# Selections a group ahead, gathers tied to sums, and the attention's turned selection made by ScalarE

## The chip, the cores and the metric

One core of a Trainium2 chip runs the whole program. The time is what the device takes from the first to the last instruction, in microseconds (us). TensorE (PE; its weight loads are PEld), VectorE (DVE), ScalarE (ACT), GpSimd (POOL) and SyncE (SP) each work through their own instructions in order and wait for each other by semaphores. Loads and stores are issued by SP, gathers by indirect DMA are issued by POOL, and all of them run on the core's 16 DMA engines.

## The reference

A graph of 12500 nodes and 212500 edges, the edges sorted by their target node. First a convolution over the edges, then an attention over the same edges; both sum over the edges of each target.

```
# convolution: per edge, weights from a small network times the source node's row, summed by target
h = silu(edge_scalars @ fc_w1 / sqrt(8)) * 1.679
w = h @ fc_w2 / sqrt(64)
agg = segment_sum(mids(w, y[src], edge_attr), dst)
x = layernorm(x + mix(x, agg))
# attention: 8 heads of 32 columns
xp = (x @ lin_w).reshape(N, 8, 32)
alpha = leaky(a_i[dst] + a_j[src], 0.2)
ex = exp(alpha - segment_max(alpha, dst)[dst])
out = segment_sum(xp[src] * ex, dst) / segment_sum(ex, dst)
x = layernorm(x + x + elu(layernorm(out) * ln_w + ln_b))
```

## The kernel before, in words

The program runs in phases: a projection of the nodes, the convolution (`convolve_in_order`, tiles named `sub_`), a phase over nodes that ends it, and the attention (`attend_in_order`, tiles named `ord_`). Everything is float32; a matmul of this type shows as two instructions in the profile.

**Convolution.** 139 groups of 12 tiles, a tile being 128 edges. For each tile POOL gathers the source rows into `xg` (L883). TensorE makes the weights of a pair of tiles (`weigh`, L913), VectorE multiplies weights and rows (`products`, L1086 and L1091) into one of 12 places of `mids`, and TensorE sums them by target through a selection matrix (`add_up`, L933). `mids_done` counts tiles multiplied, `agg_done` tiles summed. The gathers run ahead by LEAD: before the even tile k of group g, POOL waits (L882) until `mids_done` has reached 12 g + k - 6, with LEAD = 8. The sums of a group are stored by SP.

**Attention.** 119 groups of 14 tiles. The targets of a group lie in a window of 128 nodes. Four buffers (TURN) hold the edges' meta data, the gathered rows `xg` (256 features and 8 attention values per edge) and the selection `sel`. `sel` says for each edge (partition) which row of the window it belongs to; `sel_t` is the same turned over, window rows on the partitions and edges along them.

While group g is summed, group g+1 is prepared. In a step of group g, each engine has a fixed order, written out by hand:

- VectorE: `prepare(g+1)` (target minus window start, `rel`, L2248; where targets change, L2250; the selection, L2258; marks), then four parts of `weigh(g)` (rows times probabilities, L2431). Between them: `find_ends`, `chain` and `maxima` of g+1 (scans for the running maximum within a target, L2275 to L2312), the norm of group g-1 (`denominators` to `norm`), `fall` and `scale_carry` (L2410, L2418: what the previous window hands on), and at the end `logits(g+1)` (L2318 to L2331), `elu` and `add_x` of g-1 (L2397, L2404).
- TensorE: the 14 sums of group g (`add_up`, L2074, two instructions a tile), and strewn among them for g+1: 14 transposes of `sel` against the identity into PSUM (`turn_over`, L2022, in four quarters ahead of tiles 0, 3, 4 and 6), the turned ends of the scans (`turn_ends`, L2045, L2046, ahead of tile 2), the chains (L2053, ahead of tile 7), and the spread (L2033, ahead of tile 8): 14 small matmuls of `sel_t` with the window's attention values `ai`. `hand_on` (L2063, L2065, ahead of tile 4) takes out the row that the previous window hands on. A matmul with the carried row (L2117) ends the group.
- ScalarE: copy of the sums of g-1 (`copy_out`, L2154), `take_own(g+1)` (L2131, needs all gathered rows of g+1), four copies of the turned quarters from PSUM into `sel_t` (`turn_out`, L2140), `shrink` (L2199), the roots and powers of the norm (with a table load before each of L2160 and L2168), the result, and two exponentials (`exponent`, L2148, L2149).
- POOL: 14 gathers of a group (L2006), each pair waiting until the same pair of tiles four groups back has been summed; first of all the group's meta data must be there (`meta_in`, L2001).
- SP, in this order for a group: meta data (L1943) and `ai` (L1946) of a group, once `below_done` says that the group four back is past its logits; the node rows `x_rows` of the group four back (L1953), read by `add_x`; then the store of a finished group.

Of the kernel before, what the change touches and what calls it, by code (L numbers as in the profile page):

```python
# [24 lines left out]
P = 128  # L25
# [731 lines left out]
def convolve_in_order(nc, io, c, y, sums):  # L757
# [9 lines left out]
    LEAD = 8  # L767
    with Phase(nc, "sub") as ph:
# [41 lines left out]
        with nc.Block() as block:  # L810
# [56 lines left out]
            def _(pool):  # L867
# [4 lines left out]
                def turn(i):  # L872
                    for b in range(SUB_TURN):
# [957 lines left out]
def attend_in_order(nc, io, c, xpa, att, x1, out_dram):  # L1831
# [7 lines left out]
    QUARTS = math.ceil(TILES / 4)  # L1839
    PARTS = ((0, 4), (4, 8), (8, 11), (11, 14))  # L1840
    with Phase(nc, "ord") as ph:
# [4 lines left out]

        xg = ph.sb("xg", [P, TURN, TILES, WIDE])
# [4 lines left out]
        row_no = ph.sb("row_no", [P, 1])  # L1852
        step_f = ph.sb("step_f", [P, GROUPS])
# [38 lines left out]
        psum_s = ph.ps("s", [WINDOW, 4, P])  # L1892
# [10 lines left out]
        rel_done, sel_done, turned = ph.sem("rel_done"), ph.sem("sel_done"), ph.sem("turned")  # L1903
        turned_copied, ai_done = ph.sem("turned_copied"), ph.sem("ai_done")
# [27 lines left out]
        with nc.Block() as block:  # L1932
            @block.sync
            def _(sp):
# [57 lines left out]
            def _(pool):  # L1992
# [3 lines left out]
                def turn(i):  # L1996
                    for b in range(TURN):
# [3 lines left out]
                        wait_alone(pool, meta_in[b], 32 * (i + 1))  # L2001
# [12 lines left out]
            def _(pe):  # L2014
                def turn_over(g, b, q, first):

                    if q == 0:
                        wait_alone(pe, sel_done, g + 1)
                    if not (first and q == 0):
                        wait_alone(pe, turned_copied, QUARTS * g + q)  # L2020
                    for k in range(4 * q, min(TILES, 4 * q + 4)):
                        last_mm = nc.tensor.transpose(psum_s[:, k % 4], sel[:, b, k], c["ident"][:])  # L2022
                    last_mm.then_inc(turned, 1)
# [45 lines left out]
                def add_up(g, b, i, k):  # L2069

                    for k0, k1 in PARTS:
                        if k == k0:
                            pe.wait_ge(msg_done, TILES * g + k1)
# [5 lines left out]
                def turn(i):  # L2079
                    if type(i) is int and i == 0:  # L2080
# [3 lines left out]
                        for q in range(QUARTS):  # L2084
                            turn_over(0, 0, q, True)
# [4 lines left out]
                    for b in range(TURN):  # L2090
# [722 lines left out]
```

## Time and profile before

| | us |
|---|---|
| median of 3 runs | 4847.49 (4829.67 to 4847.52) |
| profiled execution | 4843.25 |
| its span, first to last instruction | 4840.8 |

| engine | busy us | share of the span |
|---|---|---|
| PE | 4389.1 | 91% |
| PEld | 2680.1 | 55% |
| DVE | 3591.7 | 74% |
| ACT | 1438.5 | 30% |
| POOL | 3310.9 | 68% |

Mean granted TensorE clock: 0.908 of full speed (1.00 is 2.4 GHz, 0.50 is 1.2 GHz). Matmuls are pipelined and their ends are modelled, so a busy PE isn't PE at its peak. The time that an engine spends on issuing, on branches and on semaphores doesn't count as busy; a POOL that issues gathers without a pause therefore shows about three quarters. A wait is put down to what released it last.

### The profile page before, as it was taken

To read this page: it belongs to the slowest core of one execution; us is meant where nothing else is said; L and a number is where in the kernel's file an instruction comes from. 1 tells how busy PE (TensorE), PEld (TensorE's weight loads), DVE (VectorE), ACT (ScalarE), POOL (GpSimd) and SP (SyncE) were. 2 spreads that over 40 slices of the span, in tenths; PEclk is the share of its full clock that TensorE was granted. 3 is DMA by queue.
4 is the path that set the end of the run, shared out by engine and by line. 5 is a ranking of instruction groups with operands and counts; after the bars stand their busy time and mean duration, and the time that the engine had idled before them with its cause. 6 is when DMAs were issued, how large, how long until landed. Compare 5 with 4: busy or idle time off the path is not lost. (4 is left out here: it accounts for less than half of the span.)

```text
span 4840.8 us, 104323 instructions
## 1 busy us (share of the span) xinstructions
PE 4389.1 (91%) x30960; PEld 2680.1 (55%) x30960; DVE 3591.7 (74%) x10563; ACT 1438.5 (30%) x3129; POOL 3310.9 (68%) x3481
## 2 busy tenths in 40 slices
PE   5999999999999999997996889899889898888887
PEld 4333333333333333335995666676666666666665
DVE  8777777777777777774444888888888888888887
ACT  4111111111111111112442444343434343444444
POOL 2777777777777777774325777777777777777772
PEclk9999999999999999998997888888888888888887
DMA  6444444444444444445763444444444444444441
GB/s 247 131 130 131 130 131 131 129 132 131 129 131 129 131 130 131 131 131 195 268 244 119 123 123 123 123 121 118 118 116 116 118 117 119 116 119 118 117 118 53
DMA packets 372837, 649.74 MB, mean 134 GB/s; under 512 B 122996, under 2 KB 242854, under 8 KB 372760
## 3 DMA queue, kind: packets, MB, share of 16 engines
q0 software_dynamic: 168896, 476.85, 34.4%
q1 hardware_dynamic: 203864, 171.98, 11.7%
q8 instruction: 33, 0.54, 0.0%
q14 instruction: 44, 0.36, 0.0%
HBM read 546.87 MB, written 101.68 MB: 134 GB/s over the span
## 5 line engine op out<-in xcount | busy, mean ns | idle before, releaser
L2006 POOL DMA_INDIRECT ord_xg<-xpa_rows,ord_meta x1666 | 1600.0, 960 | 585.5 <-issue 430.1
L883 POOL DMA_INDIRECT sub_xg<-y_rows,sub_meta x1668 | 1597.1, 957 | 524.2 <-issue 436.4
L2074 PE MATMUL ord_a<-ord_xg,ord_sel 128*128 128x264 f32 x3332 | 1174.0, 487 | 65.5 <-DVE ord_xg L2431 65.5
L933 PE MATMUL sub_a<-sub_mids,sub_sel 128*32 128x128 f32 (+1 forms) x13344 | 1010.1, 311 | 104.4 <-DVE sub_mids L1091 102.8
L2074 PEld LDWEIGHTS ord_a<-ord_xg,ord_sel 128*128 128x128 f32 x3332 | 724.2, 239 | 220.9 <-DVE ord_xg L2431 94.4
L1091 DVE TENSOR_TENSOR sub_mids<-sub_w,sub_xg 128x384 f32<-128x384 f32 x1668 | 841.9, 545 | 0.0
L1086 DVE TENSOR_TENSOR sub_mids<-sub_w,sub_xg 128x256 f32<-128x256 f32 x834 | 348.2, 418 | 578.5 <-DMA sub_xg<-y_rows,sub_meta 449.3
L1000 ACT ACTIVATE sub_agg_s<-sub_a 128x256 f32<-128x256 f32 x556 | 213.7, 384 | 1749.2 <-PE sub_a L947 1743.7
L933 PEld LDWEIGHTS sub_a<-sub_mids,sub_sel 128*32 128x32 f32 x13344 | 311.5, 108 | 676.3 <-issue 352.8
L913 PE MATMUL sub_w<-sub_fc,sub_ht 64*128 64x256 f32 x3336 | 588.9, 430 | 0.3 <-DVE sub_mids L1091 0.3
L2431 DVE TENSOR_TENSOR ord_xg<-ord_xg,ord_prob 128x1024 f32<-128x1024 f32 x476 | 510.1, 1072 | 0.0
L1071 DVE SCALAR_TENSOR_TENSOR sub_sel<-sub_dve,sub_rel,sub_meta 128x128 f32<-128x128 f32 x1668 | 498.0, 339 | 0.0
L2140 ACT ACTIVATE ord_sel_t<-ord_s 128x512 f32<-128x512 f32 x476 | 258.8, 544 | 777.3 <-PE ord_s L2022 777.0
L2022 PE MATMUL ord_s<-ident,ord_sel 128*128 128x128 f32 x1666 | 309.5, 310 | 180.1 <-DVE ord_sel L2258 126.6
L2033 PEld LDWEIGHTS ord_i<-ord_ai,ord_sel_t 128*128 128x128 f32 x3332 | 431.9, 208 | 7.8
L913 PEld LDWEIGHTS sub_w<-sub_fc,sub_ht 64*128 64x128 f32 x3336 | 252.8, 186 | 324.4 <-issue 321.4
L2033 PE MATMUL ord_i<-ord_ai,ord_sel_t 128*128 128x8 f32 x3332 | 420.9, 266 | 0.0
L2022 PEld LDWEIGHTS ord_s<-ident,ord_sel 128*128 128x128 f32 x1666 | 224.9, 159 | 312.7 <-issue 286.3
L947 PE MATMUL sub_a<-sub_agg_s,sub_hand_col 128*128 128x256 f32 x1110 | 391.6, 435 | 0.0
L947 PEld LDWEIGHTS sub_a<-sub_agg_s,sub_hand_col 128*128 128x128 f32 x1110 | 166.4, 189 | 231.4 <-issue 176.2
L900 PE MATMUL sub_h<-sub_es,sub_fc 128*128 128x384 f32 x556 | 240.8, 515 | 24.2 <-DMA sub_fc<-in_fc_w_dram 23.6
L2258 DVE TENSOR_TENSOR ord_sel<-ord_rel,ord_dve 128x1792 f32<-128x1792 f32 x119 | 240.5, 2021 | 5.6 <-issue 0.4
(189 smaller groups left out, 4298.8 us busy)
## 6 DMA issues: line engine op xcount, KB each, us to landing
sub_sum_rows<-sub_agg_s SPq DMA_DIRECT2D x139, 256.0 KB
sub_xg<-y_rows,sub_meta POOLq DMA_INDIRECT x1668
ord_xg<-xpa_rows,ord_meta POOLq DMA_INDIRECT x1666
ord_x_rows<-x_rows SPq DMA_DIRECT2D x119, 128.0 KB, 2.1
out_dram<-ord_res SPq DMA_DIRECT2D x119, 128.0 KB
xpa_rows<-mid_proj SPq DMA_DIRECT2D x14, 924.0 KB, 5.6
lin_xt<-in_x_t_dram SPq DMA_DIRECT2D x14, 896.0 KB, 12.1
y_rows<-lin_yb SPq DMA_DIRECT2D x14, 896.0 KB, 11.1
```

The source lines that it names most:

```text
L883: nc.gpsimd.indirect_dma_start(xg[:, b, k], None, y, bass.IndirectOffsetOnAxis(ids[:, b, 0, k:k + 1], 0))\
L913: mm = nc.tensor.matmul(psum_w[:, 2 * (u % 2) + h, 0:4 * MUL], ht[part, b, u], fc2[part], start=True, stop=True, skip_group_check=True)
L933: mm = nc.tensor.matmul(a[ROWS * m:ROWS * (m + 1), 0:w].rearrange("p (q f) -> p q f", f=MUL), sel[:, b, k, m], of, start=(j == 0), stop=False,
L947: nc.tensor.matmul(psum_a[s % 2][:, 0:4 * MUL], hand_col[:, b, s], agg_s[:, b if s > 0 else (b - 1) % SUB_TURN, (s - 1) % GROUP_SUBS], sta ...
L1071: a = nc.vector.scalar_tensor_tensor(out=sel[:, b, k], in0=ramp.unsqueeze(1).to_broadcast(shape), scalar=rel[:, b, k:k + 1], in1=ea[:, b, ...
L1086: nc.vector.tensor_tensor(mids[:, d:d + 2, 0::7], w[:, :, 0:2], xg[:, b, 2 * u:2 * u + 2, 0:MUL].unsqueeze(2).to_broadcast([P, 2, 2, MUL]) ...
L1091: a = nc.vector.tensor_tensor(mids[:, d + h, 1:7].rearrange("p (q c) f -> p q c f", q=2), w[:, h, 2:4].unsqueeze(2).to_broadcast(shape), x ...
L2006: nc.gpsimd.indirect_dma_start(xg[:, b, k], None, xpa, bass.IndirectOffsetOnAxis(ids[:, b, k:k + 1], 0))\
L2022: last_mm = nc.tensor.transpose(psum_s[:, k % 4], sel[:, b, k], c["ident"][:])
L2033: last_mm = nc.tensor.matmul(psum_i[:, k * HEADS:(k + 1) * HEADS], sel_t[:, k], ai[:, b], start=True, stop=True, skip_group_check=True)
L2074: mm = nc.tensor.matmul(psum_a[b % 2][:, 0:WIDE], sel[:, b, k], xg[:, b, k], start=(k == 0), stop=(k == TILES - 1 and not has(i, b, -1)), ...
L2431: nc.vector.tensor_tensor(x, x, prob[:, k0:k1].unsqueeze(3).to_broadcast([P, k1 - k0, HEADS, HEAD_DIM]), ALU.mult).then_inc(msg_done, k1 - k0)
```

## The change

It has three parts.

- Convolution: LEAD becomes 10, and the gather of the even tile k of group g waits until `agg_done` (tiles summed by TensorE), not `mids_done` (tiles multiplied by VectorE), has reached 12 g + k - 8.
- Attention, `sel`: VectorE makes it in a function of its own, `select`, two groups ahead of the sums instead of one. It stands behind the last part of `weigh(g)`, ahead of `logits(g+1)`.
- Attention, `sel_t`: the transposes and the four copies are gone, with their PSUM tile. SP loads the group's 1792 target numbers onto every partition (`targets`, 7 KB on each of 128, from one line of DRAM), counted on `meta_in`, and ScalarE makes `sel_t` from them in two passes: the absolute value of target minus (window start + row), then relu(1 - that), which is 1 where the two agree and 0 elsewhere.

TensorE's `hand_on` moves from tile 4 to tile 2, ahead of `turn_ends`.

```diff
-    LEAD = 8
+    LEAD = 10
...
-                                wait_alone(pool, mids_done, SUB_TILES * g + k - LEAD + 2)
+                                wait_alone(pool, agg_done, SUB_TILES * g + k - LEAD + 2)
...
+        targets = ph.sb("targets", [WINDOW, TURN, TILES * P], I32)
...
                     sp.dma_start(meta[:, b], io["att_meta"][bass.ds(g, 1)].rearrange("o p k -> (o p) k"))\
                         .then_inc(meta_in[b], 16)
+                    sp.dma_start(targets[:, b], io["targets"][bass.ds(g, 1), :].to_broadcast([WINDOW, TILES * P]))\
+                        .then_inc(meta_in[b], 16)
                     at = start_of(g)
                     sp.dma_start(ai[:, b], att[bass.ds(at, WINDOW), HEADS:2 * HEADS]).then_inc(meta_in[b], 16)
...
-                        wait_alone(pool, meta_in[b], 32 * (i + 1))
+                        wait_alone(pool, meta_in[b], 48 * (i + 1))
...
                 def spread(g, b, i, half, first):
-                    pe.wait_ge(turned_copied, QUARTS * g + 2 * half + 2)
                     if half == 0:
-                        pe.wait_ge(meta_in[b], 32 * (i + 1))
+                        pe.wait_ge(sel_t_done, g + 1)
+                        pe.wait_ge(meta_in[b], 48 * (i + 1))
...
                         for k in range(TILES):
+                            if k == 2 and has(i, b, -1):
+                                hand_on(g, b, not has(i, b, -2))
                             if k == 2 and more:
                                 turn_ends(g + 1, False)
-                            if k in (0, 3, 4, 6) and more:
-                                turn_over(g + 1, after, (0, 3, 4, 6).index(k), False)
-                            if k == 4 and has(i, b, -1):
-                                hand_on(g, b, not has(i, b, -2))
...
+                def select_t(g, b, i, first):
+                    act.wait_ge(meta_in[b], 48 * (i + 1))
+                    if not first:
+                        act.wait_ge(ai_done, g)
+                    flat = sel_t[:].rearrange("w k p -> w (k p)")
+                    nc.scalar.activation(flat, targets[:, b], ACT.Abs, bias=below_row[:, bass.ds(g, 1)])\
+                        .then_inc(apart, 1)
+                    act.wait_ge(apart, g + 1)
+                    nc.scalar.activation(flat, flat, ACT.Relu, scale=-1.0, bias=one[:]).then_inc(sel_t_done, 1)
...
                             take_own(g + 1, after, after_i, False)
-                            for q in range(QUARTS):
-                                turn_out(g + 1, q, False)
+                            select_t(g + 1, after, after_i, False)
...
                         weigh(g, b, 3)
+                        if has(i, b, 2):
+                            select(g + 2, (b + 2) % TURN, i + (b + 2) // TURN, not has(i, b, 2 - TURN))
                         if more:
                             logits(g + 1, after, False)
```

On TensorE, one step in the steady loop of the attention, from the end of a group (L2117) through the first half of the next, as it stood before (`ord_s` is the PSUM tile of the transposes, `ord_m` that of the turned ends and chains, `ord_a` the sums):

```order
L2117 MATMUL ord_a<-ord_carry,ord_first_row 128x264
L2022 MATMUL ord_s<-ident,ord_sel 128x128 x4
L2074 MATMUL ord_a<-ord_xg,ord_sel 128x264 x2
L2045 MATMUL ord_m<-ident,ord_ahead 8x128
L2046 MATMUL ord_m<-ident,ord_broken 8x128
L2045 MATMUL ord_m<-ident,ord_back 8x128
L2046 MATMUL ord_m<-ident,ord_broken 8x128
L2074 MATMUL ord_a<-ord_xg,ord_sel 128x264
L2022 MATMUL ord_s<-ident,ord_sel 128x128 x4
L2074 MATMUL ord_a<-ord_xg,ord_sel 128x264
L2022 MATMUL ord_s<-ident,ord_sel 128x128 x4
L2063 MATMUL ord_hand_row<-ord_agg_s,ord_hand_col 1x264
```

And the same place now, with the lines of the changed kernel (L2109 for the matmul that ends a group, L2057 for the hand row, L2039 for the ends, L2047 for the chains):

```order
L2109 MATMUL ord_a<-ord_carry,ord_first_row 128x264
L2070 MATMUL ord_a<-ord_xg,ord_sel 128x264 x2
L2057 MATMUL ord_hand_row<-ord_agg_s,ord_hand_col 1x264
L2059 MATMUL ord_hand_row<-ord_tops,ident 1x8
L2039 MATMUL ord_m<-ident,ord_ahead 8x128
L2040 MATMUL ord_m<-ident,ord_broken 8x128
L2039 MATMUL ord_m<-ident,ord_back 8x128
L2040 MATMUL ord_m<-ident,ord_broken 8x128
L2070 MATMUL ord_a<-ord_xg,ord_sel 128x264 x5
L2047 MATMUL ord_m<-ident,ord_chain_f 128x8
L2047 MATMUL ord_m<-ident,ord_chain_b 128x8
L2070 MATMUL ord_a<-ord_xg,ord_sel 128x264
```

The transposes (L2022) are gone from between the sums, and the hand row stands after two sums, ahead of the end turns.

On VectorE, the end of one step and the start of the next before (`ord_below` is the last of the logits, L2397 to L2368 are the norm of the group before, `ord_rel` opens the next step):

```order
L2331 TENSOR_TENSOR ord_below<-ord_leaky 128x112
L2397 SCALAR_TENSOR_TENSOR ord_a<-ord_a,ord_power 128x256
L2404 SCALAR_TENSOR_TENSOR ord_pre<-ord_x_rows,ord_a 128x256
L2363 BN_STATS ord_stats<-ord_pre 128x6
L2368 BN_AGGR ord_mean_var<-ord_stats 128x2
L2248 TENSOR_SCALAR ord_rel<-ord_meta,start_b 128x14
L2250 TENSOR_TENSOR ord_change<-ord_meta 128x28
L2253 MEMSET ord_own 128x8
L2258 TENSOR_TENSOR ord_sel<-ord_rel,ord_dve 128x1792
L2262 TENSOR_REDUCE ord_any_change<-ord_change 128x2
```

And now, from right behind the last part of `weigh` on (`ord_raw` to `ord_below` are the logits):

```order
L2248 TENSOR_SCALAR ord_rel<-ord_meta,start_b 128x14
L2254 TENSOR_TENSOR ord_sel<-ord_rel,ord_dve 128x1792
L2322 TENSOR_TENSOR ord_raw<-ord_i,ord_xg 128x14x8
L2323 TENSOR_TENSOR ord_raw<-ord_i,ord_best 128x14x8
L2328 SCALAR_TENSOR_TENSOR ord_leaky<-ord_raw 128x224
L2334 COPY ord_tops<-ord_leaky 128x16
L2335 TENSOR_TENSOR ord_below<-ord_leaky 128x112
L2401 SCALAR_TENSOR_TENSOR ord_a<-ord_a,ord_power 128x256
L2408 SCALAR_TENSOR_TENSOR ord_pre<-ord_x_rows,ord_a 128x256
L2367 BN_STATS ord_stats<-ord_pre 128x6
L2372 BN_AGGR ord_mean_var<-ord_stats 128x2
L2261 TENSOR_TENSOR ord_change<-ord_meta 128x28
```

`ord_rel` and `ord_sel` have moved from the start of a step to the end of the step before, ahead of the logits; what opens a step now is the comparison of targets (L2261).

On ScalarE, between the copy of the attention values of g+1 (L2131, now L2123) and the exponential of the handed-on maximum (L2199, now L2193), before:

```order
L2131 ACTIVATE ord_own<-ord_xg 128x8x14
L2140 ACTIVATE ord_sel_t<-ord_s 128x512 x3
L2140 ACTIVATE ord_sel_t<-ord_s 128x256
L2199 ACTIVATE ord_shrink<-ord_drop 1x8
L2160 ACT_TABLE_LOAD
L2160 ACTIVATE ord_std<-ord_mean_var,ln_eps_col 128x2
```

and now:

```order
L2123 ACTIVATE ord_own<-ord_xg 128x8x14
L2133 ACTIVATE ord_sel_t<-ord_targets,ord_below_row 128x1792
L2136 ACTIVATE ord_sel_t<-ord_sel_t,ord_one 128x1792
L2193 ACTIVATE ord_shrink<-ord_drop 1x8
L2155 ACT_TABLE_LOAD
L2155 ACTIVATE ord_std<-ord_mean_var,ln_eps_col 128x2
```

Four copies from PSUM (`ord_s`) have become two passes over a whole group in SBUF; the table loads (one ahead of the root, one ahead of the power) stand where they stood.

## Rows read from the trace of the kernel before

**Rows 1.** The view of one line, L883: its gathers, and their waits.

```profile
L883 POOL DMA_INDIRECT sub_xg<-y_rows,sub_meta x1668: 952/957/1107, 99.4 to 2215.2; - x186
...
  DVE sub_mids L1091: 83.2, 254
```

**Rows 2.** The view of one line, L2154: one copy a group.

```profile
L2154 ACT ACTIVATE ord_agg_s<-ord_a x119: 391/391/395, 2634.5 to 4819.7; 128x264 f32<-128x264 f32 x119
```

**Rows 3.** By stretch: PE, PEld, DVE, ACT, POOL busy (count), clock, DMA, GB/s.

```profile
2700.00:3000.00 300.00, 267.90 (x1323) 202.22 (x1323) 246.10 (x726) 120.87 (x240) 227.51 (x238) 0.83 0.45 123
3300.00:3600.00 300.00, 271.84 (x1320) 205.03 (x1320) 246.38 (x727) 122.66 (x244) 216.28 (x226) 0.82 0.43 117
```

**Rows 4.** Waits of the attention, 2700 to 4700 us: total, times, longest.

```profile
DVE ord_drop L2410 <- PE ord_hand_row L2065: 151.6, 107, 2.5
...
PE ord_s L2022 <- DVE ord_sel L2258: 112.5, 56, 2.8
```

**Rows 5.** Timeline: start, length, engine, line, tiles, [idle before <- releaser].

```profile
3600.97 0.33 SPq L1943 DMA_DIRECT2D ord_meta<-in_att_meta_dram  x1
...
3601.46 0.23 DVE L2248 TENSOR_SCALAR ord_rel<-ord_meta,start_b 128x14 f32<-128x14 int32 x1
...
3605.61 1.16 PE L2074 MATMUL ord_a<-ord_xg,ord_sel 128*128 128x264 f32 x4 [0.61 <-DVE ord_xg L2431]
...
3608.26 0.40 DVE L2294 COPY ord_broken_t<-ord_m 8x256 f32<-8x256 f32 x1
...
3610.10 0.15 DVE L2410 TENSOR_TENSOR ord_drop<-ord_hand_row,ord_tops 1x8 f32<-1x8 f32 x1 [0.62 <-PE ord_hand_row L2065]
...
3611.91 0.41 DVE L2418 TENSOR_TENSOR ord_carry<-ord_hand_row,ord_shrink 1x256 f32<-1x256 f32 x1 [0.42 <-ACT ord_shrink L2199]
...
3615.74 0.27 DVE L2318 TENSOR_TENSOR ord_raw<-ord_i,ord_xg 128x112 f32<-128x112 f32 x1 [0.28 <-PE ord_i L2033]
...
3617.54 0.42 DVE L2404 SCALAR_TENSOR_TENSOR ord_pre<-ord_x_rows,ord_a 128x256 f32<-128x256 f32 x1
...
3618.67 0.23 DVE L2248 TENSOR_SCALAR ord_rel<-ord_meta,start_b 128x14 f32<-128x14 int32 x1
...
3621.51 1.09 PE L2022 MATMUL ord_s<-ident,ord_sel 128*128 128x128 f32 x4 [2.40 <-DVE ord_sel L2258]
...
3622.92 2.13 PE L2074 MATMUL ord_a<-ord_xg,ord_sel 128*128 128x264 f32 x4 [0.33 <-DVE ord_xg L2431]
```

**Rows 6.** By stretch, TensorE: busy (count), granted clock, DMA share, GB/s.

```profile
3604.00:3620.00 16.00, 14.17 (x84) 1.00 0.45 124
3621.00:3627.00 6.00, 5.17 (x16) 0.50 0.45 127
```

**Rows 7.** Timeline of the convolution, TensorE and POOL.

```profile
1208.02 1.07 PE L933 MATMUL sub_a<-sub_mids,sub_sel 128*32 128x128 f32 x16
...
1210.63 0.96 POOL L883 DMA_INDIRECT sub_xg<-y_rows,sub_meta  x1 [0.30 <-issue]
...
1224.36 0.64 PE L933 MATMUL sub_a<-sub_mids,sub_sel 128*32 128x128 f32 x8
...
1228.71 0.95 POOL L883 DMA_INDIRECT sub_xg<-y_rows,sub_meta  x1 [0.72 <-DVE sub_mids L1091]
```

**Rows 8.** Groups of instructions by line and shape, 2700 to 4700 us.

```profile
L2022 PE MATMUL ord_s<-ident,ord_sel 128*128 128x128 f32 x1498 | 276.9, 309 | 143.8 <-DVE ord_sel L2258 112.5 <-ACT ord_sel_t L2140 30.2 <-issue 0.3
...
L2258 DVE TENSOR_TENSOR ord_sel<-ord_rel,ord_dve 128x1792 f32<-128x1792 f32 x108 | 218.3, 2021 | 5.4 <-issue 0.4
...
L2140 ACT ACTIVATE ord_sel_t<-ord_s 128x512 f32<-128x512 f32 x321 | 191.7, 597 | 570.4 <-PE ord_s L2022 570.3
...
L2140 ACT ACTIVATE ord_sel_t<-ord_s 128x256 f32<-128x256 f32 x107 | 41.1, 384 | 136.8 <-PE ord_s L2022 136.8
```

**Rows 9.** DMA issues: queue, count, KB each, median us to landing.

```profile
ord_x_rows<-x_rows SPq DMA_DIRECT2D x119, 128.0 KB, 2.1
...
lin_xt<-in_x_t_dram SPq DMA_DIRECT2D x14, 896.0 KB, 12.1
```

More of the change, by code:

```diff
@@ L1852, in attend_in_order @@
         row_no = ph.sb("row_no", [P, 1])
+        below_row = ph.sb("below_row", [P, GROUPS])
+        one = ph.sb("one", [P, 1])
         step_f = ph.sb("step_f", [P, GROUPS])
@@ L2014, in _ @@
             def _(pe):
[L2015 to L2023, printed above, removed]
                 def spread(g, b, i, half, first):
-                    pe.wait_ge(turned_copied, QUARTS * g + 2 * half + 2)
                     if half == 0:
-                        pe.wait_ge(meta_in[b], 32 * (i + 1))
+                        pe.wait_ge(sel_t_done, g + 1)
+                        pe.wait_ge(meta_in[b], 48 * (i + 1))
                         if not first:
@@ L2132, in take_own @@
                                          ACT.Copy).then_inc(own_done, 1)
-                def turn_out(g, q, first):
-                    act.wait_ge(turned, QUARTS * g + q + 1)
-                    if q == 0 and not first:
+                def select_t(g, b, i, first):
+                    act.wait_ge(meta_in[b], 48 * (i + 1))
+                    if not first:
                         act.wait_ge(ai_done, g)
-                    size = min(4, TILES - 4 * q)
-                    nc.scalar.activation(sel_t[:, 4 * q:4 * q + size], psum_s[:, 0:size], ACT.Copy)\
-                        .then_inc(turned_copied, 1)
+                    flat = sel_t[:].rearrange("w k p -> w (k p)")
[3 more added lines that the diff above has]
+                    nc.scalar.activation(flat, flat, ACT.Relu, scale=-1.0, bias=one[:]).then_inc(sel_t_done, 1)
                 def exponent(g, b, first):
@@ L2179, in turn @@
                     if type(i) is int and i == 0:
-                        act.wait_ge(set_up, 2)
+                        act.wait_ge(set_up, 11)
+                        act.wait_ge(lowered, 2)
                         take_own(0, 0, 0, True)
-                        for q in range(QUARTS):
-                            turn_out(0, q, True)
+                        select_t(0, 0, 0, True)
                         exponent(0, 0, True)
@@ L2234, in _ @@
                     .then_inc(set_up, 1)
-                dve.wait_ge(set_up, 10)
+                nc.vector.memset(one[:], 1.0).then_inc(set_up, 1)
+                nc.vector.tensor_scalar(below_row[:], c["start_b"][:], -1.0, None, ALU.mult).then_inc(lowered, 1)
+                dve.wait_ge(lowered, 1)
+                nc.vector.tensor_scalar(below_row[:], below_row[:], row_no[:], None, ALU.subtract).then_inc(lowered, 1)
+                dve.wait_ge(set_up, 11)
                 def norm_weights():
@@ L2243, in norm_weights, with select @@
                     dve.wait_ge(ln_made, 2)
-                def prepare(g, b, i, first):
-                    dve.wait_ge(meta_in[b], 32 * (i + 1))
+                def select(g, b, i, first):
+                    dve.wait_ge(meta_in[b], 48 * (i + 1))
+                    if not is_pair(g, 0):
+                        dve.wait_ge(sel_done, g)
                     nc.vector.tensor_scalar(rel[:], ids[:, b, TILES:2 * TILES], c["start_b"][:, bass.ds(g, 1)],
                                             None, ALU.subtract).then_inc(rel_done, 1)
-                    nc.vector.tensor_tensor(
-                        change[:], ids[:, b, TILES:2 * TILES].unsqueeze(1).to_broadcast([P, 2, TILES]), near[:, b],
-                        ALU.not_equal).then_inc(changes, 1)
-                    nc.vector.memset(own[:, :, 0], NEG)
                     dve.wait_ge(rel_done, g + 1)
@@ L2260, in prepare @@
                                             ALU.is_equal).then_inc(sel_done, 1)
+                def prepare(g, b, i):
+                    dve.wait_ge(meta_in[b], 48 * (i + 1))
+                    nc.vector.tensor_tensor(
+                        change[:], ids[:, b, TILES:2 * TILES].unsqueeze(1).to_broadcast([P, 2, TILES]), near[:, b],
+                        ALU.not_equal).then_inc(changes, 1)
+                    nc.vector.memset(own[:, :, 0], NEG)
                     dve.wait_ge(changes, g + 1)
@@ L2436, in turn @@
                     if type(i) is int and i == 0:
-                        prepare(0, 0, 0, True)
+                        select(0, 0, 0, True)
+                        prepare(0, 0, 0)
+                        select(1, 1, 0, True)
                         norm_weights()
@@ L2450, in turn @@
                         if more:
-                            prepare(g + 1, after, after_i, not has(i, b, 1 - TURN))
+                            prepare(g + 1, after, after_i)
                         weigh(g, b, 0)
```

11 lines of the change are left out of this document (5 added, 6 removed).

## The prediction

> **What bounds the kernel now.** The convolution's gathers run from 99.4 to 2215.2 us [rows 1], the attention's sums from 2634.5 to 4819.7 [rows 2]. I read each of the two for what sets its pace, then one step of the attention instruction by instruction.
>
> In the convolution the gathers on POOL set the pace. Their view shows 1668 of them, starts 99.4 to 2215.2, so 1.269 us from one to the next [rows 1]. A gather lasts 0.957 [rows 1]; in a stretch of the attention where POOL hardly waits there are 238 in 300 us, 1.2605 each [rows 3], so the next follows no sooner than 0.30 later. So POOL stands still for no more than 1667 x (1.269 - 1.2605) = 14 us. The wait that this change replaces is booked with 83.2 us in 254 times; at 0.30 each, 76 of those are the ordinary interval, which leaves 7.
>
> In the attention the copies of the sums (L2154, one per group) run from 2634.5 to 4819.7, 118 steps [rows 2]: 18.52 us a step. POOL's floor is 14 x 1.2605 = 17.65. It runs at that floor early (238 gathers in 300 us) and is held back later (226), because gathers may be four groups ahead of the sums and then have to wait for them [rows 3]. So the step of 18.52 belongs to VectorE and TensorE, and the gathers lie 0.87 below it.
>
> The waits there: TensorE for the selection (56 times 2.0 us, every second step), VectorE for the handed-on row (107 times, 1.4 us) [rows 4]. The timeline of one step shows how they join. From one L2248 to the next 17.21 us pass, in which VectorE stands still 0.62 for the hand row, 0.42 for ScalarE's shrink and 0.28 for the spread: it has 15.9 us of work of its own [rows 5]. The next step opens with TensorE idle for 2.40 us (the transposes of L2022 wait for L2258), and four sum matmuls then take 2.13 us instead of 1.16 [rows 5]. The granted clock says why: 1.00 (2.4 GHz) before, 0.50 (1.2 GHz) after the idle stretch [rows 6]. So the idle time at a step's start is paid twice, in itself and in a slow TensorE behind it, which makes the next step longer, the gap after it vanish, and the pattern alternate.
>
> **The convolution's gathers (LEAD, agg_done).** Before, gather pair m waits for the products of pair m-4; now for the sums of pair m-5. Sums come later than products when rows are there, earlier when VectorE waits for rows. Over 30 us I matched them by counting pairs. Pair 0 of a group is gathered at 1210.63; the sums that it would now wait for are the first half of the 16 matmuls from 1208.02, over by 1208.6: 2.0 us to spare, the least of nine pairs. The one gather that really waited (1228.71, after 0.72) would have found its sums done at 1225.0 [rows 7]. So no new wait, and 7 to 14 us of old ones go: I take 9.
>
> **TensorE loses the transposes.** 14 a group: 1498 of them at 309 ns, 276.9 us in 107 steps, 2.6 us a step [rows 8], plus their waits for L2258 (112.5 us, 1.05 a step [rows 4]). The hand row moves from tile 4 to tile 2, ahead of the end turns.
>
> **ScalarE loses four copies and gets two passes.** The copies cost 3 x 0.597 + 0.384 = 2.18 us [rows 8]. From 256 to 512 elements the cost grows by 0.213, 0.83 ns an element, so one pass over 1792 elements is 0.384 + 1536 x 0.83 ns = 1.66; two, with the wait between, some 3.5. Net +1.3 us a step. They stand behind take_own and ahead of shrink: with copy_out at about -1.5 us of a step they end at about 3, in a step with late sums at 6.7; shrink is wanted at 6.5 and the spread at about 8 or later. They are covered as long as a pass stays below some 2.5 us; ScalarE's integer input has no row here, and at twice the price (7 us) shrink and the spread would come 1 to 3 us late.
>
> **VectorE keeps its work but in another order.** L2248 and L2258 (0.23 + 2.02 [rows 5, 8]) go from ahead of the first products to behind the last ones, before logits. Alone, the subtraction no longer hides beside other work: +0.2, so 16.1 us of own work. The first products then end 4.15 - 2.25 = 1.9 us into a step (sums start 4.15 after L2248 before [rows 5]).
>
> A step at 2.4 GHz: two sums take 1.16, hand row and end turns right behind them are eight small matmuls at 0.29 or less, so the ends are turned by about 4.5. VectorE asked for them at 6.80 into a step (L2294) and for the hand row at 8.02 [rows 5]; 2.25 earlier and 0.2 later that is 4.75 and 6.0: both are there. The spread was wanted 9.85 us after the first sum and came 0.28 late; now it is wanted 13.2 - 1.9 = 11.3 after it, with 2.6 us of transposes out of its way. None of the three waits is left: 16.1.
>
> A step that opens at 1.2 GHz: two sums cost 0.97 more [rows 5], hand row and end turns by the same ratio about as much again; less the 0.25 to spare the ends come some 1.6 us late, and if the low clock lasts into the next sums the chains add 0.5. 17.7 to 18.2. A step behind late sums opens without a gap and at 2.4 GHz, but its copy_out and take_own are late by a little over 1 us: about 17.3.
>
> The gap at a step's start ended with the selection, 2.5 us into the step; now it ends with the first products at 1.9, but 2.25 us of select have gone in ahead of the step: 2.40 + 2.25 - 0.6, about 4 us. So I expect the low clock at the start of most steps: on average near 18, just above POOL's 17.65. I take 17.95: (18.52 - 17.95) x 118 = 67 us gained.
>
> The Trainium skill speaks against this part: "TensorE: Matmul & The Clock Gate", section "Why this matters for your kernels", asks to keep matmul bursts free of idle gaps, as the engine otherwise falls back to the low clock. The trace agrees (0.50 after the gap of 2.40), and by that rule a change that only empties TensorE gives part of its gain back; it is the first rival below.
>
> **The targets' transfer.** 128 x 7 KB, 917 KB a group, from SP between meta and ai. The nearest loads are 896 KB in 12.1 us to landing and 128 KB in 2.1 [rows 9]; between them I take 9, nearer to the one of its size. Three things are behind it. The gathers of that group wait for it (48 instead of 32), but they run groups ahead and POOL's floor does not change; only at the attention's start does it stand on the path: 0 to 12 us, I take 5. The gathers share the engines with it, again hidden by the lead. And x_rows is queued behind it, and read at 3617.54. The targets would go out shortly after meta (3600.97 [rows 5]), 16 us ahead of that; with a step 0.6 shorter and x_rows behind them they may take some 14.5 us before VectorE waits.
>
> The Trainium skill's "DMA: Bandwidth & Descriptors", section "Measured (HBM→SBUF, 128 partitions, SWDGE, issued from GpSimd)", has 6.15 us for 1 MB, which makes an estimate of 5.5 for the targets; by it the start would cost 2 us less and the third rival fall away. No row shows a transfer of one line to all partitions.
>
> **Sum.** 67 + 9 - 5 = 71 us off the profiled execution's 4843.25: 4772. (The median shown is 4847.49, 0.1% above that; 0.5%, 24 us, is about what a measurement of this kernel tells from no change.) Ends: 17.65 and 14 and 0 give 4843 - 103 - 14 = 4726; 18.3, 0 and 12 give 4843 - 26 + 12 = 4829.
>
> **Rivals.**
> 1. The clock eats it. If 1.2 GHz lasts in every step until the chains are spread, the ends are 1.6 us late, and five sums at 0.48 more each make the carries 2.1 late on top: 16.1 + 3.7 = 19.8. But then TensorE is left with hardly a gap and rises again, so something in between: about 18.5, that is 4843 - 9 + 5, near 4838. For it: a longer gap than before at the very place where the clock falls. Against: the transposes leave, and the step at 2.4 GHz has 1.5 us to spare below POOL's floor.
> 2. POOL binds fully: steps of 17.65, 4735 or a little below. For it: VectorE's 16.1. Against: the start at 1.2 GHz in each step.
> 3. Slower: the targets arrive late for x_rows. From 14.5 us on, each further us is a us a step, 118 in all; from about 15.1 the kernel is slower than before, at 17 us it is near 4772 + 295 = 5067. For it: 12.1 us for a transfer of this size in a stretch with other traffic, and all 128 rows read the same 7 KB. Against: 2.4 us to spare, and here the DMA engines are busy 0.43 to 0.45 of the time [rows 3].
> 4. The sums' wait stalls the convolution's gathers: POOL has no slack, so 1 us a group would be 139 us, 4911. It decides only if sums fall 2 us further behind. And the change may do nothing there, since the gathers hardly waited: that is 9 us less.
>
> **Chances.** Forecast 0.62 (its own range 4745 to 4815), POOL's floor 0.08, clock 0.19, targets 0.08, stalled gathers 0.03. Faster by over 0.5% (below 4819): forecast nearly whole, floor, a quarter of the clock's: 0.74. Within 0.5%: 0.12, from the clock's case. Slower: 0.08 + 0.03 + 0.03 of the clock's: 0.14. The range 4728 to 4840 takes in the floor and most of the clock's case and leaves out the slower ones.
>
> **What would show it.** L2154's counterpart every 17.7 to 18.2 us; no wait of TensorE for the selection, VectorE's wait for the hand row gone (151.6 us to under 20); the two ScalarE passes at 1.6 to 1.8 us each; sums at both clock levels still; gathers in the convolution at 1.26 us with no wait for sums; the targets landing within 14 us and no wait of L2408 (the sum with x) for a transfer. Wrong would be: the same 18.5 a step with more time at 0.50, a wait at x_rows, or a wait of shrink for its pass.

## The result, and the profile after

The changed kernel takes 4725.65 us (median of 8 runs, 4722.89 to 4727.66), the kernel before beside it 4839.22: a ratio of 0.9764, 95% interval 0.9753 to 0.9774. That is 114 us less, where 71 were forecast, and 2.4 us below the range's lower end. The profiled execution took 4737.33 us, with a span of 4735.1.

The page's fourth part, the chain of work that ended last, by engine and then by line:

```profile
PE 11%; POOL 11%; DVE 10%; issue 7%; DMA 4%; ACT 1%; POOLq 0%; DVEq 0%; SPq 0%; ACTq 0%
POOL ord_xg L2010 11%; PE ord_a L2070 8%; DMA ord_xg<-xpa_rows,ord_meta 4%; DVE ord_xg L2435 3%; PE ord_i L2027 1%; PE ord_hand_row L2057 1%; DVE ord_ahead L2279 1%; PE ord_m L2039 1%; PE ord_m L2040 1%; DVE ord_stats L2367 0%; DVE ord_pre L2408 0%; DVE ord_best L2279 0%; DVE ord_dve L2268 0%; DVE ord_a L2382 0%; DVE ord_leaky L2328 0%
```

The attention's gathers (L2010) and the landing of their rows head the list. The chain was followed back over less than half of the span (the engines' shares add up to 44%), so it says who, not how much.

The copies of the attention's sums, one a group, answer to [rows 2]:

```profile
L2149 ACT ACTIVATE ord_agg_s<-ord_a x119: 370/391/392, 2637.6 to 4714.4; 128x264 f32<-128x264 f32 x119
```

2076.8 us in 118 steps are 17.60 a step, against 18.52: 108.4 us, more than the whole difference of the two spans (105.7). All else together cost 2.7 in this execution.

Two stretches of the attention, columns as in [rows 3]:

```profile
2700.00:3000.00 300.00, 251.94 (x1156) 185.19 (x1155) 257.58 (x764) 154.37 (x221) 227.70 (x238) 0.80 0.58 176
3300.00:3600.00 300.00, 251.47 (x1152) 183.46 (x1151) 257.24 (x763) 155.02 (x221) 227.47 (x238) 0.80 0.59 176
```

POOL now issues 238 gathers in both, where before the later one had 226. 238 is its full rate (1.2605 us from one to the next, 17.65 us for a group of 14). The granted clock fell from 0.82 to 0.80 and the DMA share rose from 0.43 to 0.59, and neither stopped it. POOL busy for 76% looks as if it had a quarter to spare. Its waits show that it has none (2700 to 4700 us; total, times, longest):

```profile
POOL ord_xg L2010 <- issue: 447.2, 1466, 0.3
...
ACT ord_own L2123 <- DMA ord_xg<-xpa_rows,ord_meta: 314.6, 94, 5.6
PE ord_a L2070 <- DVE ord_xg L2435: 285.4, 107, 4.7
...
DVE ord_ahead L2279 <- ACT ord_own L2123: 146.6, 79, 4.2
...
POOL ord_xg L2010 <- PE ord_a L2070: 32.9, 108, 0.3
DVE ord_broken_t L2298 <- PE ord_m L2040: 22.7, 24, 1.4
```

No interval of POOL is longer than 0.3. Downstream everybody waits for its rows: ScalarE for the landing, VectorE for ScalarE's copy of them. The two waits of [rows 4] are gone. TensorE's idle stretches remain (285.4 us, as long as 4.7), now for the first products.

ScalarE's two passes (busy, mean ns), and the convolution's gathers with the wait that they have now, to compare with [rows 1]:

```profile
L2136 ACT ACTIVATE ord_sel_t<-ord_sel_t,ord_one 128x1792 f32<-128x1792 f32 x113 | 202.1, 1789 | 3.7
L2133 ACT ACTIVATE ord_sel_t<-ord_targets,ord_below_row 128x1792 f32<-128x1792 int32 x113 | 200.5, 1774 | 0.0
```

```profile
L883 POOL DMA_INDIRECT sub_xg<-y_rows,sub_meta x1668: 952/957/1108, 99.2 to 2213.5; - x186
...
  PE sub_a L933: 70.0, 204
```

In this execution the convolution's gathers gained no more than 1.5 us, and the wait for products became a wait for sums.

### The profile page after: what moved, and what is told of

The parts are those of the page before. It is cut to its first block and busy times, and to the rows that moved or that the text cites. A ratio compares the mean times of both kernels' runs of the same rounds, so it can differ in the third digit from the quotient of the medians.

```text
span 4735.1 us, 99916 instructions
## 1 busy us (share of the span) xinstructions
PE 4165.2 (88%) x29294; PEld 2477.8 (52%) x29294; DVE 3578.2 (76%) x10566; ACT 1623.8 (34%) x2891; POOL 3308.3 (70%) x3481
## 5 line engine op out<-in xcount | busy, mean ns | idle before, releaser
L883 POOL DMA_INDIRECT sub_xg<-y_rows,sub_meta x1668 | 1597.0, 957 | 522.8 <-issue 448.2
L2010 POOL DMA_INDIRECT ord_xg<-xpa_rows,ord_meta x1666 | 1597.3, 959 | 513.6 <-issue 473.7
L2070 PE MATMUL ord_a<-ord_xg,ord_sel 128*128 128x264 f32 x3332 | 1128.3, 492 | 299.1 <-DVE ord_xg L2435 298.8
L2070 PEld LDWEIGHTS ord_a<-ord_xg,ord_sel 128*128 128x128 f32 x3332 | 767.0, 244 | 511.4 <-DVE ord_xg L2435 338.5
L2027 PEld LDWEIGHTS ord_i<-ord_ai,ord_sel_t 128*128 128x128 f32 x3332 | 405.7, 198 | 9.8 <-ACT ord_sel_t L2136 2.1
L2027 PE MATMUL ord_i<-ord_ai,ord_sel_t 128*128 128x8 f32 x3332 | 394.6, 258 | 1.6 <-ACT ord_sel_t L2136 1.6
L1248 POOL DMA_INDIRECT mid_rows<-sub_sum_rows,node_row x98 | 93.8, 957 | 205.2 <-PE mid_s L1314 155.4
L2279 DVE TENSOR_TENSOR_SCAN ord_ahead<-ord_dve,ord_own 128x128 f32<-128x128 f32 x238 | 100.4, 422 | 177.0 <-ACT ord_own L2123 159.5
L2136 ACT ACTIVATE ord_sel_t<-ord_sel_t,ord_one 128x1792 f32<-128x1792 f32 x119 | 212.9, 1789 | 3.9
```

The source lines that it names most:

```text
L883: nc.gpsimd.indirect_dma_start(xg[:, b, k], None, y, bass.IndirectOffsetOnAxis(ids[:, b, 0, k:k + 1], 0))\
L2010: nc.gpsimd.indirect_dma_start(xg[:, b, k], None, xpa, bass.IndirectOffsetOnAxis(ids[:, b, k:k + 1], 0))\
L2027: last_mm = nc.tensor.matmul(psum_i[:, k * HEADS:(k + 1) * HEADS], sel_t[:, k], ai[:, b], start=True, stop=True, skip_group_check=True)
L2070: mm = nc.tensor.matmul(psum_a[b % 2][:, 0:WIDE], sel[:, b, k], xg[:, b, k], start=(k == 0), stop=(k == TILES - 1 and not has(i, b, -1)), ...
```

## The experiments

Call the step that VectorE and TensorE would take if POOL never held them back their own step, and the 17.65 us that POOL needs for a group's gathers its floor. The theory after the first look: the own step fell well below the floor, and POOL's gathers now set the pace. Rivals: their own step is 17.6 and POOL is only as slow by chance; or the rows' transfers, more now with the targets beside them, set it. Ratios are to the kernel before, run on the same chip, with a 95% interval.

### Fewer gathers, before and after

Two of a group's 14 gathers are left out from the fifth group on, so POOL's floor is 15.1 us a step and no longer binds.

```diff
-                        for k in range(TILES):
+                        for k in range(TILES - 2 if has(i, b, -TURN) else TILES):
```

> The kernel before, with the attention's last two gathers of each group left out from the fifth group on (12 of 14; the sums then take old rows for two tiles, so the output is another). POOL's floor falls from 17.65 to 15.1 us a step. If VectorE and TensorE set the pace of the kernel before, it keeps its 18.5 us a step and the time stays within 10 us. If POOL held it back in a good part of its steps, the step falls towards VectorE's work of 16.1 and the time by 100 us or more.

> The changed kernel with the same two gathers of a group left out from the fifth group on (the output is another). Theory: POOL's gathers alone set the changed kernel's 17.6 us a step, so without them the step falls to what VectorE and TensorE take, which is between 16.1 and 17.3 us: 40 to 175 us less than the changed kernel, middle 95. Rival 1: VectorE and TensorE themselves take 17.6 now, and POOL only happens to be as slow: the time stays within 10 us. Rival 2, the prediction's own working: their step is 17.95, and the time stays too.

Before: 4831.18 us, 0.9987 (0.9978 to 0.9996). After: 4658.10, 0.9622 (0.9607 to 0.9636). The copies' rows of the two, first before, then after:

```profile
L2154 ACT ACTIVATE ord_agg_s<-ord_a x119: 390/390/392, 2629.7 to 4808.3; 128x264 f32<-128x264 f32 x119
```

```profile
L2149 ACT ACTIVATE ord_agg_s<-ord_a x119: 370/371/391, 2629.9 to 4636.1; 128x264 f32<-128x264 f32 x119
```

18.46 and 17.00 us a step. So the kernel before ran at its own step, and the changed one does not: its own step is 1.46 shorter, worth 172 us in 118 steps, and POOL's floor holds back 0.60 of it, 71 us by the steps and 68 by the medians. Both rivals of a step of 17.6 or 17.95 of its own fall.

### Each part alone

`select_only` is the kernel before with the selection made two groups ahead (the transposes stay); `turned_only` the changed kernel with the selection put back ahead of the first products, so it keeps ScalarE's passes, the earlier hand row and the convolution's part, which `select_only` does not have. Each was run with all gathers and, as `_12`, with 12 of 14.

```diff
 select_only, against before:
-                            prepare(g + 1, after, after_i, not has(i, b, 1 - TURN))
+                            prepare(g + 1, after, after_i)
...
                         weigh(g, b, 3)
+                        if has(i, b, 2):
+                            select(g + 2, (b + 2) % TURN, i + (b + 2) // TURN, not has(i, b, 2 - TURN))
 turned_only, against after: the same lines the other way round
```

> The kernel before with one part of the change alone: VectorE makes the selection two groups ahead, behind the last products; the transposes, the four copies, the hand row ahead of tile 4 and the convolution stay as they were. Theory: TensorE's 14 transposes (2.6 us a step) and the wait of the ends and the hand row behind them were the larger part of what made the step 18.5, so this part alone leaves the step near 18.0 and brings about 60 us. Rival: the idle stretch at a step's start and the low clock behind it were the larger part; the transposes, whose selection is now ready, fill that stretch, the step falls to POOL's 17.65 and the time to about 4735.

> The changed kernel with the selection put back to one group ahead, ahead of the first products; ScalarE still makes the turned selection from the targets, the transposes are gone, the hand row stands ahead of tile 2. Theory: without the transposes the ends and the hand row come early enough wherever the selection is made, so the step falls to POOL's 17.65 and the time is within 10 us of the changed kernel. Rival: with the first products 2.25 us later into a step and the idle stretch of TensorE no shorter, the step stays near 18.2, some 60 us above the changed kernel.

> The selection made two groups ahead as the only change, with two gathers of a group left out from the fifth group on (the output is another), so that POOL's floor is 15.1 us a step and the step is that of VectorE and TensorE. With all gathers it took 17.7 us a step and ended 14 us behind the other variants. Theory: its own step is 17.3 to 17.7, longer than the changed kernel's 17.06, because the transposes and the late hand row are still there: 4690 to 4740. Rival: the ready transposes keep TensorE at 2.4 GHz at the start of a step, and the step falls below 17.06, to 4655 or less.

> The changed kernel with the selection put back ahead of the first products, and two gathers of a group left out from the fifth group on (the output is another), so that the step is that of VectorE and TensorE. The other part alone left that step at 17.65. Theory: without the transposes the ends come in time, and the first products 2.25 us later into a step leave TensorE the same idle stretch as in the changed kernel, so the step is near 17.1 and the time 4650 to 4675: the ScalarE part alone makes the whole change of the step. Rival: both parts are needed, the step is near 17.5 and the time 4700 or more.

| | all gathers, us | ratio | 12 of 14, us | ratio | own step, us |
|---|---|---|---|---|---|
| before | 4839.22 | 1 | 4831.18 | 0.9987 | 18.46 |
| select_only | 4741.33 | 0.9789 (0.9767 to 0.9811) | 4734.76 | 0.9782 (0.9768 to 0.9797) | 17.64 |
| turned_only | 4727.93 | 0.9759 (0.9738 to 0.9780) | 4697.76 | 0.9707 (0.9692 to 0.9721) | 17.37 |
| changed | 4725.65 | 0.9764 (0.9753 to 0.9774) | 4658.10 | 0.9622 (0.9607 to 0.9636) | 17.00 |

The own step is from the first to the last copy of the 12-gather kernels:

```profile
L2154 ACT ACTIVATE ord_agg_s<-ord_a x119: 369/391/396, 2631.0 to 4713.1; 128x264 f32<-128x264 f32 x119
```

```profile
L2149 ACT ACTIVATE ord_agg_s<-ord_a x119: 390/390/391, 2628.0 to 4678.2; 128x264 f32<-128x264 f32 x119
```

Each part shortens the own step, by 0.82 and 1.09, and together by 1.46. But with all gathers `turned_only` reaches POOL's floor, and the selection ahead alone comes within 16 us, about half of which is the convolution's part that it lacks (below). For `turned_only` and `select_only_12` the theory's numbers held. For `select_only` the result lies 6 us above its rival's and 40 below the theory's (time near 4780): What a filled opening is worth seems to have been underrated: the mean granted clock is 0.928 in this run and 0.896 in `turned_only`. `turned_only_12` lies between its two forecasts, nearer the rival's, at 17.37: both parts are needed for 17.0.

### What the low clock costs

In `after_12` every second step, from one L2261 (the comparison that opens it) to the next, is 17.3 us long, and those between are 17.0 and 16.6 in turn. The granted clock of TensorE at two openings that follow each other (columns as in [rows 6]):

```profile
3604.20:3610.20 6.00, 3.88 (x12) 0.53 0.87 285
...
3621.56:3627.00 5.44, 3.40 (x14) 0.82 0.94 281
```

And the timeline of the same two:

```profile
3606.32 2.13 PE L2070 MATMUL ord_a<-ord_xg,ord_sel 128*128 128x264 f32 x4 [3.28 <-DVE ord_xg L2435]
...
3610.45 0.41 DVE L2298 COPY ord_broken_t<-ord_m 8x256 f32<-8x256 f32 x1 [1.39 <-PE ord_m L2040]
...
3623.60 1.16 PE L2070 MATMUL ord_a<-ord_xg,ord_sel 128*128 128x264 f32 x4 [3.11 <-DVE ord_xg L2435]
...
3626.42 0.41 DVE L2298 COPY ord_broken_t<-ord_m 8x256 f32<-8x256 f32 x1
```

After an idle stretch of 3.3 the sums of the first opening run at 1.2 GHz (2.13 for four) and VectorE waits 1.39 us for the ends; in the second opening they start at 2.4 GHz (1.16) and VectorE doesn't wait there. But the low clock comes in the second step too, only later. Right behind those first sums TensorE's row is

```profile
3625.56:3627.00 1.44, 1.44 (x6) 0.50 0.96 354
```

and there it is the chains that come late (0.72 us in this step, which is 17.0 long). Both show as waits of VectorE, for the ends and for the chains (2700 to 4500 us):

```profile
DVE ord_broken_t L2298 <- PE ord_m L2040: 82.2, 82, 1.4
DVE ord_own L2309 <- PE ord_m L2047: 34.2, 75, 0.8
```

`fill_12` puts ten transposes that nobody reads into the idle stretch at a step's start:

```diff
                             if k == 0:
+                                pe.wait_ge(sel_done, g + 1)
+                                for j in range(10):
+                                    nc.tensor.transpose(psum_s[:, j % 4], sel[:, b, j], c["ident"][:])
                             add_up(g, b, i, k)
```

> The changed kernel with two gathers of a group left out from the fifth group on (the output is another), and ten transposes of the ready selection into a PSUM tile that nobody reads, ahead of the first sum of each step, where TensorE stands idle for 3 to 3.7 us. Theory: three of four steps are 17.0 to 17.4 us long and not 16.6 because TensorE is at 1.2 GHz after that idle stretch and the ends come 1.39 us late to VectorE; filled, it stays at 2.4 GHz and the steps are 16.0 to 16.6: 55 to 125 us less than the 4658 of the kernel without the transposes. Rival: the step's length is VectorE's own work and the clock does not matter, or the transposes themselves push the sums back: 4658 or more.

4546.15 us, 0.9398 (0.9383 to 0.9412): 112 us below `after_12`. Its copies, and what is left of VectorE's waits in the same stretch:

```profile
L2154 ACT ACTIVATE ord_agg_s<-ord_a x119: 370/391/396, 2628.3 to 4521.0; 128x264 f32<-128x264 f32 x119
```

```profile
DVE ord_broken_t L2303 <- PE ord_m L2041: 22.6, 17, 1.4
DVE ord_change L2266 <- issue: 8.5, 27, 0.3
```

16.04 us a step. The waits for the ends fell from 82.2 to 22.6 us and those for the chains are gone: 0.20 us a step instead of 1.10, which is 0.90 of the 0.96 us gained. (The expectation took the 17.0 steps for slow openings too; it is every second step that opens at 1.2 GHz.) So the idle stretch and the low clock behind it cost the changed kernel's own step 0.96 us. The Trainium skill's "TensorE: Matmul & The Clock Gate", section "Why this matters for your kernels", asks to leave no idle gaps between bursts of matmuls, as the clock falls back; this run agrees, with those 0.96 us a step.

### What POOL's floor covers

`pad_512` gives VectorE a memset of 512 elements more a step (485 ns); `targets_once` loads the targets of the first four groups only; `best_fill` has the ten transposes, with all gathers, in the faster version below.

```diff
 pad_512:
                         weigh(g, b, 3)
+                        nc.vector.memset(pad[:], 0.0)
 targets_once:
+                    if first:
                         sp.dma_start(targets[:, b], ...)
```

> The changed kernel with one more VectorE instruction a step, a memset of 512 elements (about 0.5 us) behind the last products. Its own step was 17.06 where fewer gathers were issued, 0.6 below POOL's 17.65. Theory: POOL's floor covers it, 0 to 25 us more than the changed kernel. Rival: VectorE's work is still on the path that sets the end, so 118 x 0.5, about 60 us more.

> The changed kernel with the targets loaded for the first four groups alone (ScalarE then turns old targets, so the output is another). The DMA engines' share falls from 0.58 to about 0.45. Theory: what paces the attention is how fast POOL issues its gathers, not how fast their rows come, so the time stays within 5 us. Rival: the targets' 917 KB a group delay the rows, and the time falls by 15 us or more.

> The faster version (gathers 24 tiles ahead, targets counted apart; 0.9753 of the kernel before) with the ten transposes ahead of each step's first sum, and all gathers. Where gathers were left out, these transposes took the step from 17.06 to 16.05. Theory: POOL's gathers now set the pace, so a step shorter by 1 us brings next to nothing: 0 to 5 us less, at the end alone. Rival: late rows and slow openings add up in single steps, and 10 us or more are to be had.

`pad_512`: 4728.18 us, 0.9763 (0.9743 to 0.9783), where 118 x 0.485 = 57 more were added to VectorE. `targets_once`: 4732.13, 0.9770 (0.9750 to 0.9790), with a DMA share of 0.45; less traffic brings nothing. `best_fill`: 4719.58, 0.9757 (0.9743 to 0.9770), the same as without the transposes; the 0.96 that they were worth without POOL's floor are worth nothing with it. The rival of the transfers falls, and so does every account in which VectorE or TensorE still sets the end.

### The convolution's part

`conv_only` is the kernel before with both convolution edits, `att_only` the changed kernel without them, `lead10_mids` the kernel before with the longer lead alone.

```diff
 conv_only and lead10_mids:
-    LEAD = 8
+    LEAD = 10
 conv_only as well:
-                                wait_alone(pool, mids_done, SUB_TILES * g + k - LEAD + 2)
+                                wait_alone(pool, agg_done, SUB_TILES * g + k - LEAD + 2)
```

> The kernel before with only the convolution's part of the change (LEAD 10, gathers tied to the sums). The prediction: 9 us less than before, gathers 1.264 us apart. Theory now, from the trace of the changed kernel: the gathers stand 1.268 us apart as before (1.269), the wait for the products has only become a wait for the sums, so 1 to 2 us less than before, nothing that can be measured. Rival: a loss, where sums come later than products.

> The changed kernel with the convolution's part undone (LEAD 8, mids_done). Theory: all of the gain is the attention's, 1 to 2 us more than the changed kernel, that is 112 us below the kernel before. Rival, from the prediction: the convolution brings 9 us of it, so 105 us below the kernel before.

> The kernel before with LEAD 10 alone, the gathers still tied to the products. The convolution's part with the tie to the sums gave 0.9983. Theory: the longer lead is what takes POOL's waits away, so this gives the same or a little more, 0.997 to 0.9985. Rival: the part's gain in the median was chance, since the gathers' last start moved by 2 to 5 us only: 0.999 to 1.000.

`conv_only`: 4829.68 us, 0.9983 (0.9974 to 0.9991), that is 8 us less (4 to 13). `att_only`: 4733.13, 0.9790 (0.9778 to 0.9803), 102 us below the kernel before, where the changed kernel is 114 below. So my theory of 1 to 2 us fell, and the prediction's 9 lies in the measured interval. `lead10_mids`: 4832.07, 0.9988 (0.9978 to 0.9998), not to be told from `conv_only` by its time. In the profiles the last gather starts at 2210.1 to 2215.2 with the old part (5 executions), at 2204.4 to 2213.5 with the new (9 executions), and at 2201.7 with the lead alone. Executions of one kernel differ by more than the term, which is why one profile read 1.5 us. The mean last start is 2212.0 with the old part and 2208.8 with the new, 3 us earlier, so the gathers show less than half of the 8; where the rest arises is not shown. The view of the lead alone:

```profile
L883 POOL DMA_INDIRECT sub_xg<-y_rows,sub_meta x1668: 952/957/1107, 99.4 to 2201.7; - x186
...
  DVE sub_mids L1091: 90.8, 298
```

Its gathers are 1.261 us apart, POOL's full rate, and its waits are the ordinary interval of 0.30 each. With the tie to the sums and the same lead, all nine profiles are slower than that (1.263 to 1.268). So the traces point to the lead as what helps and to the tie as what gives part of it back. It is one profile of that kernel, and the times do not separate the two.

### A faster version

Two waits of POOL are cut: the gathers may run 24 tiles ahead of the sums, and the targets are loaded behind `ai` and counted on a semaphore of their own, which POOL doesn't wait for.

```diff
-    LEAD = 10
+    LEAD = 24
...
-                            if k % 2 == 0 and (has(i, b, -1) or k >= LEAD):
+                            if k % 2 == 0 and has(i, b, -2):
...
                     sp.dma_start(ai[:, b], att[bass.ds(at, WINDOW), HEADS:2 * HEADS]).then_inc(meta_in[b], 16)
+                    sp.dma_start(targets[:, b], ...).then_inc(targets_in[b], 16)
```

> The changed kernel with two edits that leave POOL waiting less: the convolution's gathers may run 24 tiles ahead of the sums instead of 10, and the attention's targets are loaded behind the attention values and counted on a semaphore of their own, so that POOL's first gathers don't wait for them. Theory: POOL's gathers set the pace of both stages; the convolution's come 1.262 us apart instead of 1.265 to 1.268 (5 to 10 us less) and the attention starts 2 to 3 us earlier: 7 to 13 us below the changed kernel. Rival: the gathers' short waits are made good later anyway, and the time is that of the changed kernel within 3 us.

> The changed kernel as it is, beside the others on the same chip: 0.976 of the kernel before.

On one chip: 4718.27 us, 0.9753 (0.9739 to 0.9766), and the changed kernel again 4724.75, 0.9767 (0.9753 to 0.9780). The intervals of the ratios overlap, but the runs do not: 4716.72 to 4720.71 against 4723.71 to 4726.99. 6.5 us less, just short of the 7 to 13 expected. The gathers of this version:

```profile
L883 POOL DMA_INDIRECT sub_xg<-y_rows,sub_meta x1668: 952/957/1109, 99.3 to 2201.5; - x186
```

1.261 us apart: POOL at its full rate in the convolution too.

## Why the prediction was wrong

**What bounds the kernel before.** Right: with fewer gathers it kept its step (18.46), so VectorE and TensorE set it. Both the wait for the selection and the wait for the hand row went with the change.

**The step.** Here the prediction failed: "on average near 18, just above POOL's 17.65. I take 17.95". The own step came out at 17.00 (`after_12`), 0.95 shorter. The term that was too long is the step that opens at 1.2 GHz. It was put at 17.7 to 18.2, with the ends 1.6 late and 0.5 more for the chains; the ends came 1.39 late, the chains 0.2 or less, and the steps take about 17.3. The other steps were put between 16.1 (all at 2.4 GHz) and 17.3 (behind late sums); they take 16.6 or 17.0. And the average was taken as if nearly every step opened slowly, where in `after_12` every second one does. In the changed kernel itself, where rows come late, slow openings are indeed the majority: in 60 of the 107 steps that begin between 2700 and 4600 us, the first four sum matmuls take over 1.9 us. They cost nothing there, as POOL's floor covers them. With the own step below the floor, what happened is the rival "POOL binds fully", to which I gave 0.08: 17.65 us a step forecast there, 17.60 by the copies. Its time, "4735 or a little below", was 9 us too long.

**The clock.** The mechanism of the first rival is there, and together with the idle stretch costs 0.96 us a step (`fill_12`); only it lies wholly under POOL's floor. The prediction's own figure for a step at 2.4 GHz, 16.1, is what the filled kernel takes (16.04).

**The convolution.** 9 us forecast, 8 (4 to 13) measured, so the sign and size hold. The mechanism doesn't: "no wait for sums" was forecast, and POOL waits for sums now, 70.0 us in 204 times where 83.2 in 254 stood for products. At 0.30 each, 8.8 us of that are more than the ordinary interval, where 7.0 were before. So the old wait was replaced rather than removed, and that the number fits is in part luck. The rival of stalled gathers did not occur.

**ScalarE's passes.** 1.77 and 1.79 us against 1.66 worked out and 1.6 to 1.8 expected. They stay off the path: TensorE's spread waited for the second one 1.6 us in the whole run, VectorE never for shrink.

**The targets.** At the attention's start, 5 us was too much. POOL's first instruction of this phase, SP's issue of the first targets, and the first gather, which waited for the meta data, the targets and `ai` (`ai`, queued behind the targets, came last):

```profile
2577.75 0.15 POOL L1997 IOTA ord_row_no<- 128x1 f32 x1 [64.25 <-POOLq L142]
2578.14 0.42 SPq L1947 DMA_DIRECT2D ord_targets<-in_targets_dram  x1
...
2583.67 0.97 POOL L2010 DMA_INDIRECT ord_xg<-xpa_rows,ord_meta  x1 [5.77 <-DMA ord_ai<-att_rows]
```

The same two instructions of POOL in the kernel before:

```profile
2576.40 0.15 POOL L1993 IOTA ord_row_no<- 128x1 f32 x1 [64.26 <-POOLq L142]
...
2580.20 0.97 POOL L2006 DMA_INDIRECT ord_xg<-xpa_rows,ord_meta  x1 [3.66 <-DMA ord_ai<-att_rows]
```

5.92 us between the two now, 3.80 before: 2.1 us lost. The targets were there at most 5.5 us after their issue, not 9. The estimate of 5.5 from the Trainium skill's "DMA: Bandwidth & Descriptors", section "Measured (HBM→SBUF, 128 partitions, SWDGE, issued from GpSimd)", fits this row. No wait at x_rows came, so the third rival fell.

**The sum.** Against the kernel before's 4839.22: 108 from the step, 8 from the convolution, 2 back at the start make 114. The forecast had 67, 9 and 5. That the three add up to the microsecond is chance: `att_only` gives 102 (95 to 107) for the step and the start together, where the sum has 106, so no term is known to better than some 5 us.

## What to carry to other kernels

An engine that issues gathers can have a floor that its busy share hides: count its instructions in a stretch where it waits least, and compare every other engine's step with that. Where the own step of the others is expected near the floor, weigh the floor as the likeliest end and not as a corner, and check it by leaving a few gathers out. Once the floor binds, work saved elsewhere is free room, not time.

## What the runs showed of the hardware

- A gather of 128 rows occupies POOL for 0.957 us and the next follows 0.30 later at the soonest, whether the DMA engines are busy 0.45 or 0.59 of the time.
- Ten unread transposes in an idle stretch of TensorE shortened a step by 0.96 us where POOL's floor was lifted (17.00 to 16.04), and brought nothing where it bound (`best_fill`).
- One line of 7 KB loaded onto 128 partitions was there within 5.5 us. Apart from 2.1 us at the attention's start, 119 such loads cost the gathers nothing that could be measured (`targets_once`).
